# Dividing attention probabilities by their sums on GpSimd before the transpose, with wider head groups

## What was changed

GpSimd multiplies each head's two probability blocks by the inverse sums before the transpose; VectorE inverts the sums per head. The transposes of the inverses, their two ScalarE copies and the VectorE multiplication go; ScalarE copies a whole output bank (128x512) to `y1T` or `y2T`. The product with V is taken for 8 heads (self-attention) or 4 (cross-attention) at once instead of 4 and 2. Steps are taken in pairs: scores and maxima of two heads on even steps, transposes and copies of two heads on odd ones; `probs` has 4 slots instead of 2 and `probsT` 12 instead of 6. The units k0, k1, v0, v1 move from the early steps of the next body to steps 24 to 28. `ln_t` becomes two buffers.

```diff
-    (0, "q0", -1), (1, "k0", -1), (2, "q1", -1), (3, "k1", -1), (7, "o2", -2), (8, "v0", -1),
-    (9, "v1", -1), (10, "q2", -1), (11, "xT", 1), (12, "k2", -1), (13, "qq", 1), (14, "q3", -1),
-    (15, "xqT", -2), (16, "kk", 1), (17, "ffn", -2), (18, "v2", -1), (19, "vv", 1), (20, "v3", -1),
-    (21, "k3", -1), (22, "ctxT", 0), (23, "o1", 0), (29, "x1T", 0),
+    (0, "q0", -1), (1, "q1", -1), (3, "k2", -1), (7, "o2", -2), (8, "xT", 1), (9, "q2", -1),
+    (11, "qq", 1), (12, "q3", -1), (13, "kk", 1), (14, "k3", -1), (16, "xqT", -2), (17, "v2", -1),
+    (18, "ffn", -2), (19, "vv", 1), (20, "v3", -1), (21, "ctxT", 0), (23, "o1", 0), (24, "k0", 0),
+    (25, "k1", 0), (27, "v0", 0), (28, "v1", 0), (29, "x1T", 0),
 ]
 
-EARLY = ("k0", "v0", "k1", "v1", "k2", "v2", "k3", "v3")
-EARLY_STEP = 24
-MIDDLE_STEPS = (16, 19)
+EARLY = ("k2", "v2", "k3", "v3")
+EARLY_STEP = 26
+MIDDLE_STEPS = (14, 17)
 O2_STEPS = (4, 5, 6, 7)
 LOOP_FROM, LOOP_TO = 3, NB - 1
-OUT_USES = 2 + H // 2
+OUT_USES = 1 + H // 4
+HEAD_SLOTS, COPY_SLOTS = 4, 12
...
+def group_of(t):
+
+    size = 8 if t % STEPS < H else 4
+    return t - t % size, t - t % size + size
+
+
 def out_use(i, t):
 
     if t < 0:
         i, t = i - 1, t + STEPS
     if t < H:
-        use = t // 8 if isinstance(i, int) and i == 0 else OUT_USES * i + (t // 8 - 8)
-        return use, t % 8 == 0, t % 8 == 7
-    p = (t - H) // 2
-    use = OUT_USES * NB - 8 + p if isinstance(i, int) and i == NB else OUT_USES * i + (p - 6)
-    return use, t % 2 == 0, t % 2 == 1
+        use = 0 if isinstance(i, int) and i == 0 else OUT_USES * i - 4
+        return use, t < 8, t >= 8
+    p = (t - H) // 4
+    use = OUT_USES * NB - 4 + p if isinstance(i, int) and i == NB else OUT_USES * i - 3 + p
+    return use, True, True
...
+            def normalise(t, n):
+
+                wait_alone(pool, recip_ready, n + 1)
+                slot = t % HEAD_SLOTS
+                for q, (lo, hi) in enumerate(((0, P), (P, SC))):
+                    done = nc.gpsimd.tensor_scalar(probs[:, slot, lo:hi], probs[:, slot, lo:hi],
+                                                   recip[:, slot, q:q + 1], None, ALU.mult)
+                done.then_inc(normed, 1)
+
...
+                for t in range(STEPS):
+                    if head := head_of(i, t - 2):
+                        normalise(t - 2, head[3])
...
-                        wait(act, turned, n - 1)
+                        wait(act, turned, n - 3)
                         for q, (lo, hi) in enumerate(((0, P), (P, SC))):
-                            done = nc.scalar.activation(probs[:, t % 2, lo:hi], masked[:, t % 2, lo:hi], ACT.Exp,
-                                                        bias=neg_max[:, t % 2, q:q + 1], scale=-1.0,
-                                                        accum_out=sums[:, kind - 1, h, q:q + 1])
+                            done = nc.scalar.activation(probs[:, t % HEAD_SLOTS, lo:hi], masked[:, t % 2, lo:hi],
+                                                        ACT.Exp, bias=neg_max[:, t % 2, q:q + 1], scale=-1.0,
+                                                        accum_out=sums[:, t % HEAD_SLOTS, q:q + 1])
                         done.then_inc(probs_ready, 1)
-                    if head := head_of(i, t - 2):
-                        use, _, last = out_use(i, t - 2)
+                    first, end = group_of(t - 4)
+                    if end == t - 3 and (head := head_of(i, end - 1)):
+                        kind, _, h, n = head
+                        use, _, last = out_use(i, first)
                         if last:
-
-                            heads, o = 8 if head[0] == 1 else 2, out_parity(t - 2)
-                            act.wait_ge(recip_h_ready, use + 1)
-                            wait(act, out_taken, use - 1)
-                            nc.scalar.copy(
-                                recip[:, o].rearrange("p q (h d) -> p q h d", h=heads),
-                                recip_h[:, o, :, 0:heads].unsqueeze(3).to_broadcast([P, QT, heads, P // heads]),
-                            ).then_inc(recip_ready, 1)
-                    if head_of(i, t - 4):
-                        use, _, last = out_use(i, t - 4)
-                        if last:
-                            act.wait_ge(out_full, use + 1)
-                            o = out_parity(t - 4)
-                            nc.scalar.copy(recipT[:, o], out_bank[o][:, T:2 * T]).then_inc(recipT_ready, 1)
+                            act.wait_ge(pv_done, n + 1)
+                            dst = y1T[:] if kind == 1 else y2T[:, h // 2 - 1:h // 2 + 1]
+                            nc.scalar.copy(dst, out_bank[out_parity(first)][:].rearrange("p (k t) -> p k t", k=KC)
+                                           ).then_inc(out_taken, 1)
...
+            def masked_max(t, head):
+
+                kind, _, h, n = head
+                wait(dve, probs_ready, n - 1)
+                wait_alone(dve, scores_ready, n + 1)
+                for q, (lo, hi) in enumerate(((0, P), (P, SC))):
+
+                    done = nc.vector.tensor_tensor_reduce(
+                        out=masked[:, t % 2, lo:hi], in0=score_bank[t % 2][:, lo:hi],
+                        in1=(mask1 if kind == 1 else alibi[:, h])[:, T - (hi - lo):T],
+                        scale=-0.25 if kind == 1 else -0.125, scalar=BIG, op0=ALU.add, op1=ALU.min,
+                        accum_out=neg_max[:, t % 2, q:q + 1])
+                done.then_inc(max_ready, 1)
+
+            def invert(t, n):
+
+                wait_alone(dve, probs_ready, n + 1)
+                nc.vector.reciprocal(recip[:, t % HEAD_SLOTS], sums[:, t % HEAD_SLOTS]).then_inc(recip_ready, 1)
+
+            def copy_turned(i, t, n):
+
+                dve.wait_ge(turned, n + 1)
+                wait(dve, pv_done, slot_free(i, t))
+                nc.vector.tensor_copy(probsT[:, copy_slot(t)], probsT_bank[t % 2][:, 0:SC]).then_inc(turned_copied, 1)
+
             def body(i):
                 for t in range(STEPS):
...
-                        if out_use(i, t - 2)[2]:
-
-                            heads = 8 if kind == 1 else 2
-                            of = sums[:, kind - 1, h + 1 - heads:h + 1]
-                            dst = recip_h[:, out_parity(t - 2), :, 0:heads]
-                            if kind == 1:
-                                nc.vector.reciprocal(dst.rearrange("p q (j e) -> p q j e", e=2),
-                                                     of.rearrange("p (e j) q -> p q j e", e=2)
-                                                     ).then_inc(recip_h_ready, 1)
-                            else:
-                                nc.vector.reciprocal(dst, of.rearrange("p h q -> p q h")).then_inc(recip_h_ready, 1)
-                    if head := head_of(i, t - 5):
-                        kind, _, h, n = head
-                        use, _, last = out_use(i, t - 5)
-                        if last:
-                            dve.wait_ge(recipT_ready, use + 1)
-                            o = out_parity(t - 5)
-                            dst = y1T[:, h // 8] if kind == 1 else y2T[:, h // 2]
-                            nc.vector.tensor_tensor(dst, out_bank[o][:, 0:T], recipT[:, o], ALU.mult
-                                                    ).then_inc(out_taken, 1)
+                    if t % 2 == 0:
+                        for u in (t, t + 1):
+                            if head := head_of(i, u):
+                                masked_max(u, head)
+                    else:
+                        if head := head_of(i, t - 1):
+                            invert(t - 1, head[3])
+                        for u in (t - 3, t - 2):
+                            if head := head_of(i, u):
+                                copy_turned(i, u, head[3])
+                        if head := head_of(i, t):
+                            invert(t, head[3])
...
-            def scores(i, t):
-
-                kind, b, h, n = head_of(i, t)
-                sbk = score_bank[t % 2]
-                wait(pe, max_ready, n - 1)
-                if h == 0:
-                    pe.wait_ge(stacks_loaded, 16 * STACK_LOADS * b + 16 * STACK_LOADS)
-                for q, (lo, hi) in enumerate(((0, P), (P, SC))):
-                    done = nc.tensor.matmul(sbk[:, lo:hi], q_st[:, h, q * P:(q + 1) * P], k_st[:, h, 0:hi - lo],
-                                            start=True, stop=True)
-                done.then_inc(scores_ready, 1)
-
             def scores_of_pair(i, t):
...
+                blocks = ((0, P), (P, SC))
+                if kind == 1:
                     for e in range(2):
-                        r = D2 * e
-                        done = nc.tensor.matmul(score_bank[e][:, lo:hi], q2[r:r + D2, h // 2, q * P:(q + 1) * P],
-                                                k2[r:r + D2, h // 2, 0:hi - lo], start=True, stop=True)
-                        if q == 1:
```

(199 more changed lines are left out.)

19 lines of the change are left out of this document (2 added, 17 removed).

## What the kernel has to compute

```python
x = _layernorm(x + _L0_attn_ref(x, W_attn, b_attn, W_proj, b_proj))
x = _layernorm(x + _L0_xattn_ref(x, ctx_1024, ctx_1024, Wq, bq, Wk, bk, Wv, bv, Wo, bo))
x = _layernorm(x + _L0_ffn_ref(x, weight_q, weight_scale, bias))
# inside both attentions, per sequence and head:
#   logits = q @ k.T * scale (+ slope * (i - j)), causal
#   y = softmax(logits) @ v          then y @ W_out + b_out
```

## Where the time went without the edit

| what | value |
|---|---|
| measured time, 3 runs | 1198.7 us median, 1196.11 to 1199.35 |
| profiled execution, its time and its span | 1198.16 us, 1196.1 us |
| TensorE busy | 1099.9 us (92%) |
| VectorE, ScalarE busy | 844.4 us (71%), 826.4 us (69%) |
| GpSimd busy | 189.9 us (16%) in 214 instructions |
| GpSimd, one 128x512 fp32 addition or subtraction | 1169 to 1467 ns mean by line |
| stretch 400 to 680 us, four bodies | TensorE busy 270.99 of 280 us, granted clock 1.00 |

### Profiler output for the unedited kernel

The page is one execution under the profiler, slowest core; times in us unless marked ns, Lnnn a source line. Parts: engine busy times, 40 slices in busy tenths (PEclk is TensorE's granted clock), DMA queues, the critical chain, the costliest instruction groups (busy, mean ns, idle before and its releaser), DMA issues.

```text
span 1196.1 us, 30394 instructions
## 1 busy us (share of the span) xinstructions
PE 1099.9 (92%) x8920; PEld 866.4 (72%) x8920; DVE 844.4 (71%) x3450; ACT 826.4 (69%) x2952; POOL 189.9 (16%) x214
## 2 busy tenths in 40 slices
PE   3578999999999999999999999999999999999984
PEld 3467687877868687786868778686877778786763
DVE  4636767677867767777776778777677777768564
ACT  3557777687766768676776867677686767776561
POOL 2020112020211202021120202112020211201011
PEclk9798999999999999999999999999999999999997
DMA  8560706034070703406070340707034070700000
GB/s 262 64 84 14 98 2 86 22 50 59 13 93 0 88 18 49 58 13 93 0 95 11 49 58 13 93 0 96 10 50 57 13 93 0 89 9 10 2 9 10
DMA packets 95445, 57.94 MB, mean 48 GB/s; under 512 B 5872, under 2 KB 94192, under 8 KB 95344
## 3 DMA queue, kind: packets, MB, share of 16 engines
q1 hardware_dynamic: 94912, 56.92, 32.1%
q10 hardware_dynamic: 432, 0.01, 0.0%
HBM read 40.13 MB, written 16.78 MB: 48 GB/s over the span
## 4 chain that ended last, share of the span: by engine, by line
PE 69%; DVE 15%; issue 9%; DMA 3%; ACT 1%; SPq 1%; DVEq 1%; POOL 0%; POOLq 0%
PE proj_bank L835 13%; PE probsT_bank L964 10%; PE score_bank L954 10%; PE proj_bank L927 9%; PE proj_bank L843 9%; PE out_bank L994 8%; DVE masked L722 5%; PE out_bank L1006 3%; PE proj_bank L850 3%; PE score_bank L940 3%; DVE probsT L732 3%; DMA k_st<-parts_dram 2%; DVE neg_max L722 2%; PE proj_bank L827 1%; DVE ln_s L639 1%
## 5 line engine op out<-in xcount | busy, mean ns | idle before, releaser
L554 ACT ACTIVATE probs<-masked,neg_max 128x128 f32<-128x128 f32 (+1 forms) x1024 | 458.8, 451 | 273.3 <-DVE neg_max L722 254.6
L732 DVE COPY probsT<-probsT_bank 128x384 f32<-128x384 f32 x512 | 283.2, 553 | 25.2 <-issue 16.6
L964 PE MATMUL probsT_bank<-ident,probs 128*128 128x128 f32 x1536 | 252.7, 280 | 10.9 <-ACT probs L554 6.6
L722 DVE CUSTOM_DVE_ANT_0 masked<-score_bank,mask 128x128 f32<-128x128 f32 (+1 forms) x512 | 160.8, 352 | 123.4 <-PE score_bank L940 120.4
L722 DVE CUSTOM_DVE_ANT_0 masked<-score_bank,alibi 128x128 f32<-128x128 f32 (+1 forms) x512 | 161.1, 352 | 113.7 <-PE score_bank L954 111.2
L964 PEld LDWEIGHTS probsT_bank<-ident,probs 128*128 128x128 f32 x1536 | 175.7, 142 | 64.4 <-issue 39.7
L554 ACT ACTIVATION_READ_ACCUMULATOR probs<-masked,neg_max 128x1 f32 x1024 | 194.5, 190 | 0.0
L994 PE MATMUL out_bank<-probsT,v 128*32 128x256 f32 (+3 forms) x2048 | 166.5, 335 | 0.7 <-DVE probsT L732 0.7
L954 PE MATMUL score_bank<-k,q 64*128 64x128 f32 (+1 forms) x1024 | 118.5, 349 | 26.2 <-DVE neg_max L722 24.0
L994 PEld LDWEIGHTS out_bank<-probsT,v 128*32 128x32 f32 (+1 forms) x2048 | 88.8, 122 | 62.5 <-issue 29.3
L927 PE MATMUL proj_bank<-wo_s,y2T 128*128 128x256 f32 x512 | 121.5, 382 | 0.0
(11 more groups left out here) (111 smaller groups left out, 2003.7 us busy)
## 6 DMA issues: line engine op xcount, KB each, us to landing
parts_dram<-parts SPq DMA_DIRECT2D x32, 384.0 KB, 3.3
q_st<-parts_dram SPq DMA_DIRECT2D x96, 128.0 KB, 5.6
k_st<-parts_dram SPq DMA_DIRECT2D x96, 128.0 KB, 9.8
x_in<-in_x SPq DMA_DIRECT2D x16, 256.0 KB, 4.3
c_in<-in_ctx SPq DMA_DIRECT2D x16, 256.0 KB, 4.4
out<-y_out SPq DMA_DIRECT2D x16, 256.0 KB, 10.8
k<-in_wk SPq DMA_DIRECT2D x1, 1024.0 KB, 9.2
v<-in_wv SPq DMA_DIRECT2D x1, 1024.0 KB, 11.3
```

The lines of the kernel that those rows point to most:

```text
L554: done = nc.scalar.activation(probs[:, t % 2, lo:hi], masked[:, t % 2, lo:hi], ACT.Exp, bias=neg_max[:, t % 2, q:q + 1], scale=-1.0, accum ...
L722: done = nc.vector.tensor_tensor_reduce(out=masked[:, t % 2, lo:hi], in0=score_bank[t % 2][:, lo:hi], in1=(mask1 if kind == 1 else alibi[: ...
L732: nc.vector.tensor_copy(probsT[:, copy_slot(t - 2)], probsT_bank[t % 2][:, 0:SC]).then_inc(turned_copied, 1)
L964: done = nc.tensor.transpose(probsT_bank[s][:, c * P:(c + 1) * P], probs[:, s, c * P:(c + 1) * P], ident[:])
```

## On the chip

The edit cost 11.2% of the run time.

The changed kernel takes 1333.2 us (median of 4 runs, 1332.43 to 1334.42), the kernel before 1198.87 us beside it: ratio 1.112, 95% interval 1.1107 to 1.1137. It is 134 us slower. A body in the steady part takes 78.5 us instead of 69.7, counted from one start of the reduction before the quantising, which comes once per body, to the next: 314.1 and 278.7 us for four bodies. (The stretch of 280 us ahead of the prediction holds a little more than four.)

What follows compares the result with a forecast made beforehand. TensorE was taken to bound the loop, busy 270.99 of 280 us; 1198.7 us less up to 80 of TensorE work plus 30 lost in uneven pairs gave about 1149, predicted as 1148 us, range 1110 to 1190.

Steps and rivals of the forecast that it cites:

- mostly hidden by the two steps of slack: GpSimd's multiplication, an estimated 1.1 us per head, 36 of 65 us per body, would mostly not delay the transposes.
- Taking work off TensorE: Transposes of inverse sums (about 36 us), their weight loads (about 28) and fewer V product groups (some 15) save up to 80 us.
- the new order gives some back: In pairs with few units TensorE loses an estimated 2 us per body, 30 us in all.
- uneven pairs that run at the ring of VectorE and ScalarE: Pairs with few other units take the time of maxima, exponentials and inversion, 2.9 us per pair, so TensorE loses time.
- The strongest case against, 1280 us: Exponentials don't overlap and GpSimd's queue delays transposes: about 75 us per body, 1280 us; slower by over 0.3% had chance 0.13.
- the ring through the exponentials: VectorE inverts a pair's sums before the next maxima; at 1.28 us per exponential, with its units, about 75 us per body.
- GpSimd's queue: In the 1280 us case, work queued on GpSimd delays the transposes; no separate size given.

## Looking back

### Why the prediction was wrong

It forecast 1148 us, faster. The kernel took 1333 us, 134 us more than before.

**The main cause.** GpSimd's multiplication stands between the exponential and the transpose, and TensorE, which issues in order, stands at the transposes until it is done: 36.4 us in some four steady bodies. With the multiplication alone left out the kernel took 1174.5 us, so it costs 159 us. With only the first block of each head multiplied (626 ns instead of 1535 ns per head) it took 1244.8 us in one run, so the loss follows GpSimd's time per head.

**The step that failed: "mostly hidden by the two steps of slack".** The multiplication was priced at 1.1 us per head from GpSimd's 512-element additions, scaled by length; that left out what an instruction costs at any length. It measured 609 ns for 128 columns and 926 ns for 256, or 1.53 us. Worse, it was weighed by its share of a body (36 of 65 us), as work, when what counts is delay: two heads come one behind the other (3.0 us), at times behind GpSimd's own additions, and TensorE can reach the transposes sooner than that. At the longest wait it had only 0.40 us of other products before the first head's transposes. With GpSimd's own additions cut to 4 elements the kernel took 1289.5 us, so at most 44 us of the loss are waiting in GpSimd's list. The other 115 us stay with those additions nearly gone.

That it is not GpSimd's rate is shown for one order only: with transposes, copies and products one pair later the kernel took 1281.6 us with the multiplication and 1283.9 us without. But that order loses 109 us by other waits, so whether one more pair of slack would also hide the multiplication in a 68 us body stays open.

**What the waits did to TensorE's work was not in the sum.** In four steady bodies the multiplication cost 314.1 - 273.0 = 41.1 us against a stretch without it at full clock: 25.4 us of idle time of TensorE and 15.7 us by which the same work took longer. Nearly all of the 15.7 us is in two lines, the transposes of the probabilities (64.6 against 54.7 us) and the large products of the V projection (45.1 against 39.4 us). The V products ran at the lower clock: after the longest wait, 2.88 us, it was at 1.2 GHz for 3.4 us of full work, and six of them took 2.51 us in the chain of waits, against 1.41 us behind a wait of 0.70 us that left the clock at 1.00. The Trainium skill's page "TensorE: Matmul & The Clock Gate" (Part 1: The HAM clock gate) says that a TensorE that has idled runs at the lower clock until it has been busy again; this trace agrees for the long wait, with 0.52 through it and after it. The transposes lost otherwise too: their mean duration rose by 5% (276 to 290 ns) and their busy time by 18%, so they overlapped less with each other and with the products before them. In all 15.8 of the 267.4 us of work, in one stretch per body at 0.50 to 0.51, ran at the lower clock, which by its two levels costs an estimated half of that, 8 of the 41 us. Without the multiplication, four bodies with 6.4 us of work at the lower clock kept TensorE busy 254.7 us and four without any 251.7 us, which is 3.0 us for 6.4.

**What was right, and the sizes.** Taking work off TensorE does pay, as forecast. Without the multiplication TensorE was busy 251.7 us in four bodies against 269.7 before, 18.0 x 4 = 72 us over sixteen bodies where up to 80 were forecast. That the new order gives some back was right in sign and small in size: idle time went from 9.0 to 21.3 us in four bodies, 49 us over sixteen where 30 were forecast. Together that is 23 us, and the order without the multiplication gains some 25. The reason given, uneven pairs that run at the ring of VectorE and ScalarE, is not the main one: 12 of the 21.3 us come in two waits of 1.5 us per body behind the branch of the loop, where VectorE stands 2.9 us (last section).

**The strongest case against, 1280 us,** named the ring through the exponentials, with GpSimd's queue beside it. The ring of VectorE and ScalarE is not what broke: it is there without the multiplication, at 68.3 us per body. GpSimd's delay was.

### What to carry to other kernels

Price work moved to an idle engine by the delay it puts between two steps of the busy engine, two heads in a row and behind that engine's own list, and not by its share of the time; compare that with the slack in the pairs that have least other work. If the busy engine waits long enough for its clock to fall, add the time at the lower clock to the idle time. And let a control without the moved work go with each new order: here it showed that the order was a gain of 25 us, and that one more pair of slack, as built, was a loss of 109 us.

### What the runs showed of the hardware

A multiplication by a per-partition scalar on GpSimd took 609 ns at 128 columns and 926 ns at 256, so an estimated (926 - 609) / 128 = 2.5 ns per further column and some 290 ns besides. A subtraction of two tensors took 1172 ns at 512 columns and 217 ns when it was cut to 4, so an estimated 1.9 ns per further column. The Trainium skill's "GPSIMD Engine Reference" (4.1 Engine selection) calls operations with one tensor input roughly line-rate and advises VectorE for elementwise work. The rate does not fit: this trace has the one-input form slower per column than the two-input one, and VectorE's own multiplication form at 256 columns, in the layer norms of the kernel before, took 402 ns. The advice was not tried, for no run puts this multiplication on VectorE.

An instruction of VectorE took longer beside GpSimd. A quantising step on 128x512 elements that started together with a GpSimd addition of 1.26 us took 1.53 us, and 1338 ns on average over the changed kernel; with the additions cut to 4 elements it took 463 ns on average. VectorE's copies of the transposed probabilities took 552 ns both with GpSimd busy 75% of the time and with it busy 16%.

VectorE stood for 2.9 us once per body with no releaser that the profile shows, at the first maxima of a body; the row is of the changed kernel's waits in some four bodies. Without the multiplication it is there too (11.8 us, 4 times), so it is not GpSimd's doing.

```profile
DVE masked L736 <- issue: 11.7, 4, 2.9
```

The chain of waits of the changed kernel shows what it is: VectorE's own control instructions (DVEq) of L338, the line of the loop, stand before and after it.

```profile
553.05 0.07 DVEq L338
553.12 0.15 DVE recip L746
553.27 2.58 issue
555.85 0.06 DVEq L338
```

So it is the branch back to the start of the body. Without the multiplication VectorE's branch and its next instruction of that line start at 764.1 and 766.9 us, ScalarE's at 762.6 and 762.8, TensorE's at 761.4 and 761.6. The kernel before has VectorE's at 422.36 and 425.14, and no wait of TensorE over 0.3 us there. In the new order the maxima of two heads come directly behind the branch, and TensorE waits for them and then for the copies (here in the run without the multiplication):

```profile
768.48 0.50 PE L955 MATMUL score_bank<-k_st,q_st 96*128 96x128 bf16 x4 [1.53 <-DVE neg_max L734]
770.48 1.52 PE L1005 MATMUL out_bank<-probsT,v 128*64 128x256 f32 x16 [1.50 <-DVE probsT L750]
```

Why VectorE's branch takes 2.8 us and the others' 0.2 us stays open.
